# Row sums of the adjacency matrix: 32 by 32 transposes and run sums on VectorE and one matmul, in place of four one-column matmuls

### Which function is being tuned?

```python
h = relu(layernorm(x))                         # x: 4096 x 256
deg = sum(adj, axis=1, keepdims=True) + 1e-5   # adj: 4096 x 4096
h_neigh = (adj / deg) @ h
out = h_neigh @ W_neigh.T + b_neigh + h @ W_self.T + b_self
result = x + relu(out)
```

### What was edited?

`sum_degrees` becomes one matmul per group. DVE first transposes `sums` by 32 x 32 squares (into a half of `total` that is done with), then adds up each run of 32 elements: `part`, 128 x 16, holds in partition 32 g + i and column c the sum over partition quarter g of row 32 c + i. The one matmul with a fixed 0/1 matrix `fold` adds the four quarters; `degrees` then picks of every four columns the one of its own quarter by a 0/1 mask `in_quarter` and a sum over four. `fold` is made once on POOL (a memset and seven affine selects, each behind a wait for the last), `in_quarter` once on DVE at the start. The diff, cut:

```diff
-        ones = sb("ones", [P, 1])
+        fold = sb("fold", [P, P])
+        in_quarter = sb("in_quarter", [P, UI, 4])
+        part = sb("part", [P, R // 32])
+        picked = sb("picked", [P, UI, 4])
...
+            def make_fold():
+
+                nc.gpsimd.memset(fold[:, :], 0.0).then_inc(s_fold, 1)
+                for n, d in enumerate(range(-96, 128, 32)):
+                    pool.wait_ge(s_fold, n + 1)
+                    nc.gpsimd.affine_select(out=fold[:, :], in_=fold[:, :], compare_op=ALU.not_equal, fill=1.0,
+                                            base=d, pattern=[[-1, P]], channel_multiplier=1).then_inc(s_fold, 1)
...
-            nc.gpsimd.memset(ones[:, :], 1.0).then_inc(s_ones, 1)
...
+                if s == 28:
+                    make_fold()
...
+                nc.vector.tensor_tensor(sums[:, :], total[:, q % 3, 0, :], total[:, q % 3, 1, :], ALU.add).then_inc(s_sums, 1)
+
+                dve.wait_ge(s_sums, q + 1)
+                nc.vector.transpose(total[:, q % 3, 0, :], sums[:, :]).then_inc(s_flipped, 1)
+                dve.wait_ge(s_flipped, q + 1)
                 if q >= 1:
                     dve.wait_ge(s_summed, q)
-                nc.vector.tensor_tensor(sums[:, :], total[:, q % 3, 0, :], total[:, q % 3, 1, :], ALU.add).then_inc(s_sums, 1)
+                nc.vector.tensor_reduce(part[:, :], total[:, q % 3, 0, :].rearrange("p (c s) -> p c s", s=32), AX.X, ALU.add) \
+                  .then_inc(s_part, 1)
...
-                nc.vector.tensor_scalar(deg[:, 0, :], banks[:, SUMMED, 0:UI], DEG_EPS, None, ALU.add).then_inc(s_deg, 1)
-                dve.wait_ge(s_deg, q + 1)
+                if q == 0:
+                    dve.wait_ge(s_quarter, 5)
+                nc.vector.tensor_tensor(picked[:, :, :], banks[:, SUMMED, 0:R // 32].rearrange("p (t n) -> p t n", n=4),
+                                        in_quarter[:, :, :], ALU.mult).then_inc(s_deg, 1)
+                dve.wait_ge(s_deg, 3 * q + 1)
+                nc.vector.tensor_reduce(deg[:, 2, :], picked[:, :, :], AX.X, ALU.add).then_inc(s_deg, 1)
+                dve.wait_ge(s_deg, 3 * q + 2)
+                nc.vector.tensor_scalar(deg[:, 0, :], deg[:, 2, :], DEG_EPS, None, ALU.add).then_inc(s_deg, 1)
+                dve.wait_ge(s_deg, 3 * q + 3)
...
+            nc.vector.memset(in_quarter[:, :, :], 0.0).then_inc(s_quarter, 1)
+            dve.wait_ge(s_quarter, 1)
+            for n in range(4):
+                nc.vector.memset(in_quarter[32 * n:32 * n + 32, :, n], 1.0).then_inc(s_quarter, 1)
...
-                pe.wait_ge(s_sums, q + 1)
+                pe.wait_ge(s_part, q + 1)
...
-                for t in range(UI):
-                    last = nc.tensor.matmul(banks[:, SUMMED, t:t + 1], sums[:, t * P:(t + 1) * P], ones[:, :],
-                                            start=True, stop=True)
-                last.then_inc(s_summed, 1)
+                nc.tensor.matmul(banks[:, SUMMED, 0:R // 32], fold[:, :], part[:, :], start=True, stop=True) \
+                  .then_inc(s_summed, 1)
```

More of the change, by code:

```diff
@@ L78, in gnn_layer @@
         consts = sb("consts", [P, 3, 2])
-        deg = sb("deg", [P, 2, UI])
+        deg = sb("deg", [P, 3, UI])
         banks = ctx.enter_context(nc.psum_tensor("banks", [P, 8, 512], F32))
@@ L96, in gnn_layer @@
         s_ident = sem("ident_ready")
-        s_ones = sem("ones_ready")
+        s_fold = sem("fold_step_done")
+        s_quarter = sem("in_quarter_ready")
+        s_flipped = sem("sums_flipped")
+        s_part = sem("part_sums_ready")
         s_consts = sem("consts_ready")
@@ L565, in turn @@
                 if q >= 1:
-                    pe.wait_ge(s_deg, q)
+                    pe.wait_ge(s_deg, 3 * q)
                 for k in range(KC):
@@ L593, in sum_degrees @@
             def sum_degrees(q):
-                pe.wait_ge(s_sums, q + 1)
+                pe.wait_ge(s_part, q + 1)
                 pe.wait_ge(s_htlo, 2 * q + 2)
                 if q == 0:
-                    pe.wait_ge(s_ones, 1)
+                    pe.wait_ge(s_fold, 8)
                 else:
-                    pe.wait_ge(s_deg, q)
-                for t in range(UI):
-                    last = nc.tensor.matmul(banks[:, SUMMED, t:t + 1], sums[:, t * P:(t + 1) * P], ones[:, :],
-                                            start=True, stop=True)
-                last.then_inc(s_summed, 1)
+                    pe.wait_ge(s_deg, 3 * q)
+                nc.tensor.matmul(banks[:, SUMMED, 0:R // 32], fold[:, :], part[:, :], start=True, stop=True) \
+                  .then_inc(s_summed, 1)
             def weigh(q):
```

### What did one profiled run look like?

One profiled execution on the slowest core, in us unless ns is written; L12 is line 12 of the kernel. 1 busy time (PEld: TensorE's weight loads), 2 busy tenths in 40 slices (PEclk: granted clock), 3 DMA queues, 4 the chain that ended last, 5 costly groups with the idle time before them and its releaser, 6 DMA issues.

```text
span 446.2 us, 5606 instructions
## 1 busy us (share of the span) xinstructions
PE 424.2 (95%) x2057; PEld 352.9 (79%) x2057; DVE 353.5 (79%) x421; ACT 207.3 (46%) x265; POOL 113.1 (25%) x107
## 2 busy tenths in 40 slices
PE   6699899997999799999999999999999999999995
PEld 4587577685898688888888888888888888888884
DVE  5587798987968957769797797969878797969934
ACT  2664466666445145427342643426344453426311
POOL 3456386631021023304400312005100132005020
PEclk9899999999899899999999999999999999999999
DMA  8789999999642444553655464544745355554401
GB/s 260 243 270 310 308 298 301 317 302 295 220 154 94 115 169 143 188 176 121 223 162 171 139 214 163 185 146 142 242 163 201 103 194 184 188 187 140 145 1 47
DMA packets 25770, 85.03 MB, mean 191 GB/s; under 512 B 2832, under 2 KB 4368, under 8 KB 25744
## 3 DMA queue, kind: packets, MB, share of 16 engines
q1 hardware_dynamic: 23440, 76.29, 50.2%
q0 software_dynamic: 2304, 8.39, 9.1%
HBM read 80.48 MB, written 4.19 MB: 190 GB/s over the span
## 4 chain that ended last, share of the span: by engine, by line
PE 69%; DVE 13%; DMA 9%; issue 3%; ACT 3%; POOL 2%; SPq 0%; DVEq 0%; ACTq 0%; POOLq 0%
PE banks L552 19%; PE banks L554 18%; PE banks L553 18%; PE banks L578 10%; DMA adj_raw<-adj_in 8%; DVE adj_lo L412 4%; DVE total L424 3%; ACT adj_hi L279 2%; PE banks L602 1%; PE banks L569 1%; DVE stats L375 1%; ACT h_row L282 1%; POOL rstd L203 1%; DMA x_sb<-x_in 1%; POOL shift L204 1%
## 5 line engine op out<-in xcount | busy, mean ns | idle before, releaser
L412 DVE TENSOR_TENSOR adj_lo<-adj_raw,adj_hi 128x1024 fp32r<-128x1024 f32 x127 | 164.8, 1298 | 75.4 <-ACT adj_hi L279 75.0
L552 PE MATMUL banks<-adj_hi,h_hi 128*128 128x512 f32 x508 | 202.1, 398 | 11.3 <-DVE adj_lo L412 8.3
L279 ACT ACTIVATE adj_hi<-adj_raw 128x1024 fp32r<-128x1024 f32 x127 | 134.3, 1057 | 161.8 <-PE banks L554 141.3
L554 PE MATMUL banks<-adj_lo,h_hi 128*128 128x512 f32 x508 | 199.4, 392 | 0.0
L553 PE MATMUL banks<-adj_hi,h_lo 128*128 128x512 f32 x508 | 199.4, 392 | 0.0
L424 DVE TENSOR_TENSOR total<-total,adj_raw 128x1024 f32<-128x1024 f32 x104 | 126.4, 1216 | 0.0
L552 PEld LDWEIGHTS banks<-adj_hi,h_hi 128*128 128x128 f32 x508 | 96.3, 190 | 35.5 <-DVE adj_lo L412 9.3
L554 PEld LDWEIGHTS banks<-adj_lo,h_hi 128*128 128x128 f32 x508 | 96.1, 189 | 20.7
L553 PEld LDWEIGHTS banks<-adj_hi,h_lo 128*128 128x128 f32 x508 | 96.2, 189 | 18.6
L246 POOL TENSOR_TENSOR x_sb<-x_sb,own 128x1024 f32<-128x1024 f32 x7 | 39.0, 5573 | 173.3 <-ACT own L342 173.3
L282 ACT ACTIVATE h_row<-x_sb,shift,rstd 128x256 f32<-128x256 f32 x62 | 32.8, 588 | 21.6 <-POOL shift L209 21.6
(11 more groups left out here) (67 smaller groups left out, 270.6 us busy)
## 6 DMA issues: line engine op xcount, KB each, us to landing
adj_raw<-adj_in SPq DMA_DIRECT2D x127, 512.0 KB, 3.4
total_dma<-adj_in POOLq DMA_DIRECT2D x16, 512.0 KB, 8.4
x_sb<-x_in SPq DMA_DIRECT2D x15, 256.0 KB, 7.7
rows_out<-x_sb SPq DMA_DIRECT2D x7, 512.0 KB, 5.0
adj_raw<-adj_in SPq DMA_DIRECT2D x2, 256.0 KB, 3.3
rows_out<-x_sb SPq DMA_DIRECT2D x4, 128.0 KB, 1.8
x_sb<-x_in SPq DMA_DIRECT2D x2, 128.0 KB, 2.7
w_raw<-w_neigh SPq DMA_DIRECT2D x1, 256.0 KB, 5.9
```

The lines of the kernel that those rows point to most:

```text
L279: nc.scalar.activation(adj_hi[:, r, :, :], adj_raw[:, r, :, :], ACT.Copy).then_inc(s_hi, 1)
L412: nc.vector.tensor_tensor(adj_lo[:, r, :, :], adj_raw[:, r, :, :], adj_hi[:, r, :, :].bitcast(F32), ALU.subtract).then_inc(s_lo, 1)
L552: nc.tensor.matmul(bank, h_hi[:, j, feats], adj_hi[:, r, a, :], start=first, stop=False)
L554: done = nc.tensor.matmul(bank, h_hi[:, j, feats], adj_lo[:, r, a, :], start=False, stop=last)
```

### How fast was the old version?

| what | value |
|---|---|
| median of 3 runs | 448.98 us (448.11 to 449.23) |
| the profiled execution's own time | 448.25 us |
| its span, first to last instruction | 446.2 us |
| PE busy | 424.2 us, 95% of the span |
| DVE busy | 353.5 us, 79% |
| ACT busy | 207.3 us, 46% |
| POOL busy | 113.1 us, 25% |

### What was expected?

PE, busy 95% of the span, was taken to bound the kernel. PE's gain -4.7, group 0's join +1.44, other joins 0 and `fold` +0.4 gave -2.9 us: 446.1 us from 448.98, range 444.2 to 449.9 (forecast's own 444.3 to 447.3).

### Faster or slower?

The kernel now needs 1.0% less time.

The changed kernel takes 444.76 us (median of 6 runs, 444.27 to 448.1) against 450.02 for the kernel before in the same comparison (6 runs, 448.11 to 451.44): ratio 0.990, 95% interval 0.9859 to 0.9941. By this ratio, which comes from all the runs and not from the two medians, that is 4.5 us less, between 2.7 and 6.3; the medians are 5.3 apart. The forecast was 2.9 us less, 446.1. Single executions of either kernel lie up to 4 us apart in this comparison, so terms near 1 us are read from the traces and not from the medians.

What follows compares the result with a forecast made beforehand.

Steps and rivals of the forecast that it cites:

- the join of group 0: DVE, `join_sums(0)`: nothing absorbs the two added instructions, so `ht_lo` and `own_product(0)` come 1.44 us later.
- the wait above 2 us: Sign of being wrong: DVE's wait for `total_dma`, 0.88 us in join 0 before, grows above 2 us.
- the fall of the clock near 123: Sign of being wrong: PE's granted clock falls near 123 us, around `own_product(0)`.
- TensorE's gain: `sum_degrees` on PE: two records instead of eight save 0.59 us per group, 4.7 us in all; bounds 2.5 and 6.3.
- The joins: DVE, each `join_sums`: two added instructions, 0.69 us each plus 0.03 per wait, 1.44 us together; bounds 0.9 to 2.5.
- Group 1: DVE, `join_sums(1)`: one-input instructions fit while POOL adds x, cost 0; a rival at 0.12 had +1.44, 447.5 us.
- Groups 2 to 7: DVE, later joins: idle time behind join 2 and spare time in the others hide the added instructions, cost 0.
- The small instructions of `degrees`: DVE, `degrees`: four small instructions instead of two, +0.4 us per group, hidden in DVE's idle time, cost 0.
- `fold`: POOL from 95.20: memset and selects take 4 us, just fit ahead of the transfer at 99.87; +0.4 us taken.
- The rival of late transfers: POOL, 95.20 to 105.30: selects stall, join 0 comes 6.0 us late, +4.5, 453.5 us; chance 0.16, half for around 450.
- The clock alone: PE idles about 2 us before `own_product(0)` and its clock falls there: +1.8, 447.9 us; chance 0.10.
- The forecast's price of 1.76: Cost of a fallen PE clock: 24 matmuls behind the 3.20 us pause took 4.63 us instead of 2.87.

Runs made afterwards that it cites:

- run 9: The changed kernel once more, unaltered, with `fold` made at s = 28: 444.36 us, ratio 0.9877 against the kernel before.
- run 1: The kernel before with `sum_degrees` as one 16-column matmul and nothing added on DVE or POOL (degrees wrong): 442.5 us, ratio 0.9868.
- run 2: The kernel before with the transpose and the reduce added in each `join_sums`, result unused: 450.44 us, ratio 1.0006.
- run 8: The kernel before with two additions of two SBUF inputs, 0.69 us each, added in each `join_sums`: 452.16 us, ratio 1.0068.
- run 3: The kernel before with the eight POOL instructions that make `fold` added at s = 28, `fold` unused: 449.15 us, ratio 0.9989.
- run 10: The changed kernel with `fold` made at s = 32, behind the last accumulating transfer, as in run 4: 445.14 us, ratio 0.990 against the kernel before.
- run 4: The changed kernel with `fold` made at s = 32 instead of 28, behind the last accumulating transfer: 444.42 us, ratio 0.9884 against the kernel before.
- run 11: The kernel before, four matmuls kept, with `join_sums(0)` and `join_sums(1)` moved behind `turned_low(0)` and `turned_low(1)`: 444.56 us, ratio 0.990.
- run 6: The changed kernel with `fold` at s = 32 and `join_sums` of groups 0 and 1 behind their `turned_low`: 438.15 us, 0.9761 against the kernel before.
- run 5: The changed kernel with `fold` at s = 32 and `join_sums(0)` alone moved behind `turned_low(0)`: 441.64 us, ratio 0.9831 against the kernel before.
- run 7: The kernel before with `join_sums(0)` alone moved behind `turned_low(0)`: 448.01 us, ratio 0.9972.

### Why was the prediction right, point by point?

The mechanism is as forecast: PE gains in each group, the join of group 0 pays, the other seven don't. The sizes were off in two terms, both to the same side, so the median came out at the lower end of the forecast's own 444.3 to 447.3. Two of the signs that it named for being wrong did show in the first profile, the wait above 2 us and the fall of the clock near 123; run 9 shows neither.

- **TensorE's gain** was the right term, and under-sized: 0.59 us per group were forecast, with 0.10 per record; two records take 0.13, so 0.66 lie in the records. Between the ends of `sum_degrees(1)` and `sum_degrees(6)` the kernel before takes 391.95 - 159.77 = 232.18 us and the changed one 391.07 - 162.36 = 228.71 (starts of the unit matmul behind each): 3.47 in five groups, 0.69 each, 5.5 in all. Run 1 measured 5.9.
- **The joins.** Two instructions of 0.7 us each: measured 0.71 and 0.69. Group 0 pays: `own_product(0)` was 1.77 us late in run 2 and 1.55 in run 9, forecast 1.44 and what `fold` adds. Group 1 doesn't: shown by the 11.52 us of run 2 and the counter-test of run 8. Groups 2 to 7 don't: DVE's 45.64 of 52 us.
- **The small instructions of `degrees`**, four of 0.17 to 0.18 us, were hidden: DVE still waits 1.38 us ahead of the last `p_lo`, where it had waited 1.82.
- **`fold`.** The forecast took +0.4 for it. Runs 3, 9 and 10 show no cost; this term was too high, and run 3 leaves at most 0.5. The reading behind it was wrong too: memset and selects were to take 4 us and fit ahead of the last transfer but one, and took 7.2 (94.11 to 101.33). The rival of late transfers did not come about all the same: behind the late transfer POOL still had 2.38 us to spare before PE let the last one go. For the forecast that was luck, since it had counted on fitting in ahead of both. Its premise half did: the selects stood behind DVE instructions (median 1.08 us apiece, against 0.48), but got in at the next border between two of them, not only in DVE's pauses; the DVE neighbours took 1.30 instead of 1.22 us. By the Trainium skill, SBUF — State Buffer, "Who interferes with whom", the shared ports are an exclusive lock, and whoever issues first keeps them for its whole instruction (said there of VectorE's two-port modes; of two SBUF inputs it says that they contend). The trace agrees for one instruction at a time. The long addition of x stood while several DVE instructions ran one behind the other, which that rule alone doesn't give.
- **The clock alone** was a rival at 0.10. It came about in single executions: in the changed kernel's first profile (4.67 us pause, 24 matmuls 5.16 us at a mean granted clock of 0.55) and in run 4 (3.11 us, 4.63), not in runs 2, 9 and 10, with pauses of 1.53, 1.23 and 1.35 us. What tells them apart lies 10 us earlier. In every profile PE idles 1.85 to 3.90 us for `p_lo` near 110. The stretch from 112 to 114 behind it, in the kernel before, the changed kernel's first profile, run 4 and run 9 (length, PE busy, granted clock, DMA share, GB/s):

```profile
112.00:114.00 2.00, 2.00 (x6) 0.50 0.94 369
112.00:114.00 2.00, 2.00 (x15) 1.00 1.03 369
112.00:114.00 2.00, 2.00 (x13) 1.00 1.00 354
112.00:114.00 2.00, 2.00 (x7) 0.55 0.98 387
```

  A granted clock of 0.50 is the lower level, 1.2 GHz; 1.00 is 2.4 GHz. Where the clock fell there (the kernel before, runs 2, 8, 9 and 10), PE needed 10.93 to 10.97 us from its first matmul behind that pause to the end of the last unit ahead of `own_product(0)`; where it stayed up (the first profile and run 4), 9.43. So PE came 1.5 us earlier to a place where it waits for DVE, idled longer, and the clock fell there instead. In the first profile the 4.67 us are the 1.23 of run 9, 1.54 of that kind, 1.53 because the whole stretch began earlier (109.41 against 110.94) and 0.37 for a later `ht_lo`. The price of the fall in the first profile is 5.16 - 3.13 = 2.0 us: 5.5 - 1.9 for the late start - 2.0 = 1.6, the difference of the two spans (446.2 and 444.6). The forecast's price of 1.76 set `own_product(1)` against `weigh(0)`; against `own_product(0)` of the same profile it is 4.63 - 3.13 = 1.5.
- **The size** then: -5.5 + 1.55 = -4.0 between the kernel before's profile and run 9's, in both of which the clock fell near 112 and stayed up at `own_product(0)`. The forecast was -2.9; 0.8 of the difference is TensorE's term, the rest `fold`.

### What carries over to other kernels?

Four one-column matmuls cost 0.79 us here and one of 16 columns 0.13, so it is the number of matmuls that costs and not their columns: turn several into one with fixed weights, and pay on an engine with time to spare. Then ask not how long the new instructions are but what stands queued behind them at each place: six of eight places were free, one was free because the instructions read a single input while GpSimd held the other port, and one cost their full length. A gain as large as that of the single matmul, 4.5 us in the kernel before (run 11) and 5 to 6 in the changed one (run 6 against runs 4, 9 and 10), came from moving the two early joins behind the instruction that TensorE waits for.

### What did the runs show of the hardware?

- TensorE's clock doesn't follow from a pause's length alone. Pauses of 3.19 to 3.24 us before `own_product(1)` were followed by 24 matmuls in 4.46 to 4.64 us in the kernel before, in the changed kernel's first profile and in runs 2, 4, 5, 7, 9 and 10, yet in 3.13 and 3.14 us in runs 3 and 1, behind 3.21 us each. Near 110 a pause of 2.29 us was followed by the lower clock (run 1) and one of 2.96 us wasn't (run 6). Why is open.
- Single executions of the kernel before ran from 446.19 to 452.85 us in one comparison of 23, more than the whole effect of the change.
